# b2 of four dense layers: from a GpSimd add on the residual to a matmul in PSUM

## The chip, the cores and the metric

The kernel runs on one core of a Trainium2 chip. The metric is the device time of one execution in microseconds. The core has TensorE (matmuls and transposes into PSUM), VectorE, ScalarE and GpSimd, each working through its own instruction stream, and SyncE, which issues most DMAs. They meet at semaphores only.

## The reference

The whole program is a small language-model tower over 2048 tokens: an embedding with a decaying memory, four dense layers of width 128, an output head, self-attention, a mixture of eight experts, windowed attention and a second mixture. The change touches only the dense layers:

```python
for i in range(N_LAYERS):                      # 4
    h = _ln(x, cms_ln_g[i], cms_ln_b[i])       # over 128 features
    h = gelu(einsum('bsd,df->bsf', h, cms_W1[i]) + cms_b1[i])    # 128 -> 512
    h = einsum('bsf,fd->bsd', h, cms_W2[i]) + cms_b2[i]          # 512 -> 128
    x = x + h
```

`x` has 2048 rows of 128 and `cms_b2[i]` is one row of 128, the same for every token.

## The kernel before, in words

The 2048 tokens lie as 16 tiles of 128 tokens over the 128 partitions, and four tiles make a group. A step is one layer on one group, so there are 16 steps: `n = 4 i + g` for layer `i` and group `g`. The residual `x` is half of the buffer `stream`; the other half, `xb`, holds the residual with the bias b2 already added.

One step goes round the engines as follows.

- VectorE takes statistics of `x` (lines 995 and 998, four operations each).
- GpSimd makes the reciprocal root from them (`ln_root`, lines 659 and 660). Then it runs `add_b2` (line 667): `xb = x + b2[i]` over 128x512 elements.
- VectorE normalizes `x` into `hn` by four operations, one per tile (line 1007). They need the root, not the sum.
- TensorE transposes `hn` (line 1393), and ScalarE copies the result with gain and shift: as fp16 into `hp` (line 835) and as fp32 into `hT` (line 836).
- VectorE takes the fp16 rest into the low half of `hp` (line 1096).
- TensorE's `up` makes twelve fp16 matmuls of 512 columns. The first four need only the high half of `hp`; before the fifth it waits for the low half. ScalarE applies GELU and writes `gT` in fp32 (line 843).
- TensorE's `down` makes 16 fp32 matmuls of 128x128 on 128 columns into one PSUM bank: four tiles times four pieces of the 512. Every matmul is recorded at line 1387, and each fp32 one appears in the trace as two instructions.
- VectorE adds that bank to `xb` and writes `x` (line 1132).

Which step is where in each engine's stream is written out by hand: `PLAN` sorts all pieces of work by a number, and every engine walks through it. On TensorE the order is `up n`, transposes of `n + 1`, `down n − 1`. On VectorE it is normalizing `n + 2`, the low half of `n + 1`, then the addition of `down n − 1` with the statistics of step `n + 3`. On GpSimd it is the root and the add for `n + 3`. Ahead of the steps come the embedding of the four groups, with which the first steps are interleaved. Single pieces of later work are put between the steps: the fp16 weight pairs of the dense layers (`w1`, lines 1028 and 1029) and of everything behind (`prep`). `prep` 4 and 5 fall at 102 to 107 us.

The embedding (`embedded`) interleaves fp16 and fp32: for each tile one fp16 matmul (`onehot` on `etable`) and one fp32 matmul (`mems` on `w_f`), both 128x128 on 128 columns.

GpSimd sets up constants first, by a row of memsets in `more_constants`, and waits for b2 before its first root. b2 comes as one DMA that repeats the four rows over all partitions (256 KB, line 548).

Two other bias rows are already added by TensorE: `bias_p` holds the upper fp16 half of the bias in partition 0 and the lower in partition 32, zeros between, and the stationary operand is 33 rows of ones (`ones16`).

Of the kernel before, what the change touches and what calls it, by code (L numbers as in the profile page):

```python
# [8 lines left out]
F16 = mybir.dt.float16  # L9
I32 = mybir.dt.int32  # L10
U32 = mybir.dt.uint32
ALU = mybir.AluOpType
# [3 lines left out]
P = 128  # L16
# [41 lines left out]
def build(nc, a, out):  # L58
    NB, S = a["x"].shape
    V, D = a["L0_tok_emb"].shape  # L60
    L, _, FF = a["L0_tok_cms_W1"].shape
    FC = FF // P
# [5 lines left out]
    GT = 4  # L68
# [16 lines left out]
    STEP = [(i, g) for i in range(L) for g in range(NG)]  # L85
    NSTEP = len(STEP)
    AT = {lg: n for n, lg in enumerate(STEP)}
# [59 lines left out]
    with ExitStack() as ctx:  # L147
        def sb(name, shape, dt=F32):
            return ctx.enter_context(nc.sbuf_tensor(name, shape, dt))
# [8 lines left out]
        ones16 = sb("ones16", [P, P], F16)  # L158
# [37 lines left out]
        w1 = sb("w1", [D, L, FF])  # L196
        w1p = sb("w1p", [D, 2, L, FF], F16)
        w2 = sb("w2", [P, L, FC, D])
        b2 = sb("b2", [P, L, D])
        head_w = sb("head_w", [D, W])  # L200
        head_b = sb("head_b", [P, W])
        gate_b = sb("gate_b", [P, E])
# [19 lines left out]
        BR = 33  # L222
# [10 lines left out]
        ln_t = sb("ln_t", [P, 2, GT, D])  # L233
        stream = sb("stream", [P, 2, NT, D])
        x = stream[:, 0, :, :]
        xb = stream[:, 1, :, :]
        hn = sb("hn", [P, NG, GN])
        hT = sb("hT", [P, 2, GN])
        hp = sb("hp", [P, 2, 2, GN], F16)
# [234 lines left out]
        for what, n in PLAN2:  # L474
# [4 lines left out]
            if what == "xnorm":  # L479
# [9 lines left out]
        rows_back = [sem(f"rows_back_{k}") for k in range(XG)]  # L489
        gathered = [sem(f"gathered_{g}") for g in range(NG)]  # L490

        pool_step, ident_ready, const_ready, zeros_ready, xb_ready, rstd_ready, sd_ready, plo_ready, vlo_ready, parts_ready = map(
            sem, ["pool_step", "ident_ready", "const_ready", "zeros_ready", "xb_ready", "rstd_ready", "sd_ready",
                  "plo_ready", "vlo_ready", "parts_ready"])

        dve_step, neg_ready, decay_ready, stats_ready, table_ready, etable_ready, hot_ready, w1_ready, x_ready, hn_ready, hp_ready, prep_ready = map(
            sem, ["dve_step", "neg_ready", "decay_ready", "stats_ready", "table_ready", "etable_ready", "hot_ready", "w1_ready", "x_ready",
                  "hn_ready", "hp_ready", "prep_ready"])
        z0_ready, zs_ready, goh_ready, gd_ready, idx_ready, ye_ready, smx_ready = map(
            sem, ["z0_ready", "zs_ready", "goh_ready", "gd_ready", "idx_ready", "ye_ready", "smx_ready"])  # L500
# [11 lines left out]
        def bm(ap, n):  # L512

            return ap.unsqueeze(1).broadcast_to([ap.shape[0], n, ap.shape[1]])

        def over_partitions(ap, n=P):

            return bass.AP(ap.tensor, ap.offset, [[0, n]] + [list(d) for d in ap.ap])

        def row(ap):  # L520
            return ap.unsqueeze(0)

        def group(g):
            return slice(g * GT, (g + 1) * GT)
# [5 lines left out]
        def _(sp):  # L530
# [14 lines left out]
            sp.dma_start(r_b1[:, :], a["L1_ffn_router_b1"].unsqueeze(1)).then_inc(in_rows, 16)  # L545
            sp.dma_start(w1[:, 0, :], a["L0_tok_cms_W1"][0]).then_inc(in_w1[0], 16)
            sp.dma_start(w2[:, 0, :, :], a["L0_tok_cms_W2"][0].rearrange("(c p) d -> p c d", p=P)).then_inc(in_w2[0], 16)
            sp.dma_start(b2[:, :, :], over_partitions(a["L0_tok_cms_b2"])).then_inc(in_b2, 16)
            for i in range(1, L):
                sp.dma_start(w1[:, i, :], a["L0_tok_cms_W1"][i]).then_inc(in_w1[i], 16)  # L550
                sp.dma_start(w2[:, i, :, :], a["L0_tok_cms_W2"][i].rearrange("(c p) d -> p c d", p=P)).then_inc(in_w2[i], 16)
# [48 lines left out]
        def _(pool):  # L600
# [7 lines left out]
            def signal(ins, s, value):  # L608
                ins.then_inc(s, 1)
                pool.wait_ge(s, value)  # L610
# [9 lines left out]

            signal(nc.gpsimd.memset(keep_mem.rearrange("p (t s) -> p t s", s=P)[:, :, 0:1], 0.0), const_ready, 4)

            signal(nc.gpsimd.memset(zeros, 0.0), zeros_ready, 1)

            def more_constants():
# [28 lines left out]
            def ln_root(key):  # L654

                k = LNS.index(key)
                pool.wait_ge(stats_ready, k + 1)
                eps = EPS * TS16 * TS16 if key[0] == "y" else EPS
                link(nc.gpsimd.tensor_scalar_add(ve[:, k % LB, :], mv[:, k % LB, :, 1], eps))  # L659
                signal(nc.gpsimd.tensor_tensor(rstd[:, k % LB, :], ve[:, k % LB, :], neg_half[:, :], ALU.pow), rstd_ready, k + 1)  # L660

            def add_b2(n):

                i, g = STEP[n]
                k = NEXT.index(n)
                pool.wait_ge(x_ready, k + 1)
                signal(nc.gpsimd.tensor_tensor(xb[:, group(g), :], x[:, group(g), :], bm(b2[:, i, :], GT), ALU.add), xb_ready, k + 1)  # L667

            more_constants()
            pool.wait_ge(in_b2, 16)  # L670
            for what, n in PLAN:
                if what == "embed":
                    ln_root(("y", n))
                if what == "stream":
                    ln_root(("c", AT[0, n]))
                    add_b2(AT[0, n])
                if what == "down" and STEP[n][0] + 1 < L:
                    m = AT[STEP[n][0] + 1, STEP[n][1]]
                    ln_root(("c", m))
                    add_b2(m)  # L680
                if what == "head":
                    ln_root(("a0", n))
                if what == "context":
                    ln_root(("f0", n))
                if what == "zeros":

                    halves = xbuf[0:SLOTS, :].rearrange("(i p k) w -> i p (k w)", i=2, p=P)
                    for i in range(2):
                        nc.gpsimd.dma_start(halves[i], zeros.bitcast(F16)).then_inc(zero_rows, 16)
                if what == "scatter":  # L690
                    pool.wait_ge(zero_rows, 32)

                    pool.wait_ge(idx_ready, n + 1)
                    for t in range(n * GT, (n + 1) * GT):
                        nc.gpsimd.indirect_dma_start(out=xbuf[:, :], out_offset=bass.IndirectOffsetOnAxis(ap=idx_s[:, t:t + 1], axis=0),  # L695
                                                     in_=zs[:, t, :], in_offset=None).then_inc(scattered, 16)
# [285 lines left out]
        def _(dve):  # L982
# [104 lines left out]
            def w1_pair(i):  # L1087
                dve.wait_ge(in_w1[i], 16)
                weight_pair(w1p[:, 0, i, :], w1p[:, 1, i, :], w1[:, i, :], WS16).then_inc(w1_ready, 1)

            def turn_pair(n):

                k = HT.index(("hT", n))
                dve.wait_ge(hi_ready, n + 1)
                turn.wait_read(dve, ("hT", n))
                v.tensor_tensor(hp[:, n % 2, 1, :], hT[:, k % 2, :], hp[:, n % 2, 0, :], ALU.subtract).then_inc(hp_ready, 1)  # L1096
# [30 lines left out]
            def down(n):  # L1127

                i, g = STEP[n]
                dve.wait_ge(outp.filled, outp.number(("o", n)))  # L1130
                dve.wait_ge(xb_ready, NEXT.index(n) + 1)
                v.tensor_tensor(x[:, group(g), :], outp.bank(("o", n))[:, :].rearrange("p (t d) -> p t d", t=GT), xb[:, group(g), :],  # L1132
                                ALU.add).then_inc(x_ready, 1)
                dve.wait_ge(x_ready, NG + n + 1)
                dve.sem_inc(outp.freed["dve"], 1)
                if i + 1 < L:
                    ln_stats(("c", AT[i + 1, g]), lambda j: x[:, g * GT + j, :])
# [55 lines left out]
            for what, n in PLAN:  # L1193
                if what == "memory":
                    memory(n)
                if what == "embed":
                    if outp.at["y", n] == outp.at["y", 0]:
                        dve.wait_ge(in_norm, 32)
                    embed(n)
                if what == "stream":  # L1200
                    stream_in(n)
                if what == "norm":
                    layer_norm(n)
                if what == "w1":
                    w1_pair(n)
                if what == "turn":
                    turn_pair(n)
                if what == "down":
                    down(n)
                if what == "prep":  # L1210
                    prep(n)
                if what == "head":
                    head(n)
                if what == "context":
                    context(n)
                if what == "znorm":
                    attend_norm(n)
                if what == "fnorm":
                    ln_rows(("f0", n))
                if what == "gate":  # L1220
                    gate(n)
                if what == "place":
                    place(n)
# [161 lines left out]
        def _(pe):  # L1385
            def mm(o_, l_, r_, start=True, stop=True):
                return nc.tensor.matmul(o_, l_, r_, start=start, stop=stop)  # L1387
# [73 lines left out]
            def down(n):  # L1461
                i = STEP[n][0]
                key = ("o", n)
                wide.wait_read(pe, ("h", n, FC - 1))
                pe.wait_ge(in_w2[i], 16)
                outp.wait_free(pe, key)
                for j in range(GT):
                    for c in range(FC):
                        last = mm(outp.bank(key)[:, j * D:(j + 1) * D], gT[:, n % 2, c, j * P:(j + 1) * P], w2[:, i, c, :],
                                  start=(c == 0), stop=(c == FC - 1))  # L1470
                last.then_inc(outp.filled, 1)

            def z_turned(key):
# [252 lines left out]
```

## Time and profile before

| | |
|---|---|
| runs | 391.85, 402.04, 393.63 us; median 393.63 |
| profiled execution | 392.09 us, span 390.2 us |
| mean granted TensorE clock | 0.826 |
| TensorE matmuls, weight loads | 272.7 us (70%), 190.8 us (49%) |
| VectorE | 266.0 us (68%) |
| ScalarE | 173.6 us (44%) |
| GpSimd | 168.2 us (43%) |
| chain that ended last | PE 35%, DVE 25%, POOL 13%, ACT 10%, issue 10%, DMA 3% |
| matmuls of the down projection | 512 instructions, 59.9 us |
| the GpSimd adds, line 667 | 16, 20.3 us |

In the profile PE is TensorE, PEld its weight loads, DVE VectorE, ACT ScalarE and POOL GpSimd; SP is SyncE. Busy shares are averages over stages with different limits. The dense layers with the embedding take the time from about 15 to 166 us. The chain of waits follows the end of the kernel back: for each piece of work, what released it. Ends of matmuls are modelled, so distances between starts say more than durations.

### The profile page before, as it was taken

To read this page: it belongs to the slowest core of one execution; us is meant where nothing else is said; L and a number is where in the kernel's file an instruction comes from. 1 tells how busy PE (TensorE), PEld (TensorE's weight loads), DVE (VectorE), ACT (ScalarE), POOL (GpSimd) and SP (SyncE) were. 2 spreads that over 40 slices of the span, in tenths; PEclk is the share of its full clock that TensorE was granted. 3 is DMA by queue.
4 is the path that set the end of the run, shared out by engine and by line. 5 is a ranking of instruction groups with operands and counts; after the bars stand their busy time and mean duration, and the time that the engine had idled before them with its cause. 6 is when DMAs were issued, how large, how long until landed. Compare 5 with 4: busy or idle time off the path is not lost.

```text
span 390.2 us, 6231 instructions
## 1 busy us (share of the span) xinstructions
PE 272.7 (70%) x2005; PEld 190.8 (49%) x2005; DVE 266.0 (68%) x925; ACT 173.6 (44%) x308; POOL 168.2 (43%) x216
## 2 busy tenths in 40 slices
PE   1536588999989999885311970066675797889784
PEld 0322356867757778874311860032343455455533
DVE  1678779688986742579860442668986589876756
ACT  4627145646457464331011320067695884725150
POOL 7233333436424321223673007765866345725140
PEclk9999579999999999985555895558788889968688
DMA  2873000001000000000003022530000000000000
GB/s 62 233 148 88 2 1 0 3 0 69 2 1 2 0 2 0 3 0 1 16 26 80 19 53 20 19 16 0 2 2 1 3 0 2 16 0 13 2 15 13
DMA packets 18917, 9.09 MB, mean 23 GB/s; under 512 B 13653, under 2 KB 17477, under 8 KB 18885
## 3 DMA queue, kind: packets, MB, share of 16 engines
q1 hardware_dynamic: 17558, 7.00, 7.6%
q0 software_dynamic: 1184, 1.71, 4.0%
q8 instruction: 16, 0.26, 0.3%
q14 instruction: 15, 0.12, 0.1%
q10 hardware_dynamic: 144, 0.00, 0.0%
HBM read 6.34 MB, written 2.36 MB: 22 GB/s over the span
## 4 chain that ended last, share of the span: by engine, by line
PE 35%; DVE 25%; POOL 13%; ACT 10%; issue 10%; DMA 3%; SPq 1%; DVEq 0%; POOLq 0%; ACTq 0%
PE bank L1387 31%; POOL rstd L660 5%; DVE st L995 4%; POOL expert_rows L695 4%; DVE hn L1007 3%; ACT gT L897 3%; PE bank L1401 3%; POOL stream L667 2%; DVE mv L998 2%; POOL yg L702 2%; DVE hp L1096 1%; PE bank L1393 1%; DVE stream L1132 1%; DMA yg<-expert_outputs,idx_g 1%; DVE zf L1007 1%
## 5 line engine op out<-in xcount | busy, mean ns | idle before, releaser
L659 POOL TENSOR_SCALAR ve<-mv 128x4 f32<-128x4 f32 x36 | 9.4, 262 | 124.2 <-DVE mv L998 124.2
L843 ACT ACTIVATE gT<-bank,cols 128x512 f32<-128x512 f32 x64 | 39.0, 688 | 50.1 <-PE bank L1387 50.1
L1387 PE MATMUL bank<-w,gT 128*128 128x128 f32 x512 | 59.9, 275 | 0.0
L1387 PEld LDWEIGHTS bank<-w,gT 128*128 128x128 f32 x512 | 58.4, 192 | 0.0
L1387 PE MATMUL bank<-hp,w1p 128*128 128x512 f16 x192 | 49.6, 404 | 8.8 <-DVE hp L1096 8.1
L1007 DVE TENSOR_SCALAR hn<-stream,mv,rstd 128x128 f32<-128x128 f32 x64 | 32.7, 570 | 19.7 <-POOL rstd L660 19.7
L660 POOL TENSOR_TENSOR rstd<-ve,neg_half 128x4 f32<-128x4 f32 x36 | 39.7, 1102 | 3.1 <-POOL ve L659 0.2
L1387 PEld LDWEIGHTS bank<-hp,w1p 128*128 128x128 f16 x192 | 18.7, 102 | 33.4 <-DVE hp L1096 14.3
L767 ACT ACTIVATE zT<-bank 128x512 f16<-128x512 f16 x16 | 9.4, 594 | 55.0 <-PE bank L1401 55.0
L1387 PE MATMUL bank<-gT,qbd 128*128 128x512 f32 x32 | 25.0, 886 | 7.9 <-ACT qbd L767 7.9
L1401 PE MATMUL bank<-ident,zs 128*128 128x128 f16 x64 | 8.2, 272 | 31.5 <-DVE zs L1019 31.5
L702 POOL DMA_INDIRECT yg<-expert_outputs,idx_g x16 | 16.2, 1010 | 29.6 <-DMA expert_outputs<-w1p 25.0
L1401 PE MATMUL bank<-ident,w 128*128 128x128 f16 x148 | 14.8, 254 | 16.9 <-DMA w<-expert_rows 12.7
L767 ACT ACTIVATE w1p<-bank 128x1024 f16<-128x1024 f16 x16 | 16.4, 1022 | 19.9 <-PE bank L1401 19.6
L1401 PEld LDWEIGHTS bank<-ident,w 128*128 128x128 f16 x148 | 11.9, 116 | 25.9 <-DMA w<-expert_rows 12.8
L1401 PEld LDWEIGHTS bank<-ident,zs 128*128 128x128 f16 x64 | 5.7, 123 | 35.4 <-issue 26.0
L730 POOL TENSOR_TENSOR w<-w 128x512 f16<-128x512 f32 x16 | 18.6, 1163 | 8.7 <-ACT w L926 4.2
L723 POOL TENSOR_TENSOR hn<-hn,smx 128x512 f32<-128x512 f32 x16 | 16.8, 1051 | 9.7 <-issue 4.7
L667 POOL TENSOR_TENSOR stream<-stream,b 128x512 f32<-128x512 f32 x16 | 20.3, 1268 | 1.3
L1387 PE MATMUL bank<-x_w,stream 128*128 128x128 f32 x96 | 20.3, 365 | 0.0
L695 POOL DMA_INDIRECT expert_rows<-zs,idx_s x16 | 15.7, 981 | 8.6 <-issue 4.3
L1387 PEld LDWEIGHTS bank<-x_w,stream 128*128 128x128 f32 x96 | 16.4, 252 | 3.9 <-issue 3.9
(225 smaller groups left out, 610.6 us busy)
## 6 DMA issues: line engine op xcount, KB each, us to landing
w<-in_L_tok_cms_W_dram SPq DMA_DIRECT2D x8, 256.0 KB, 7.2
wst<-in_L_ffn_w_dram SPq DMA_DIRECT2D x2, 512.0 KB, 5.3
expert_rows<-yg POOLq DMA_DIRECT2D x2, 320.0 KB, 2.8
w<-expert_rows SPq DMA_DIRECT2D x5, 128.0 KB, 2.5
expert_outputs<-w1p SPq DMA_DIRECT2D x4, 160.0 KB, 2.1
e_w<-in_L_ffn_w_dram SPq DMA_DIRECT2D x8, 64.0 KB, 2.2
out_dram<-w SPq DMA_DIRECT2D x4, 128.0 KB, 2.0
b<-in_L_tok_cms_b_dram SPq DMA_DIRECT2D x1, 256.0 KB, 6.7
```

The source lines that it names most:

```text
L660: signal(nc.gpsimd.tensor_tensor(rstd[:, k % LB, :], ve[:, k % LB, :], neg_half[:, :], ALU.pow), rstd_ready, k + 1)
L667: signal(nc.gpsimd.tensor_tensor(xb[:, group(g), :], x[:, group(g), :], bm(b2[:, i, :], GT), ALU.add), xb_ready, k + 1)
L695: nc.gpsimd.indirect_dma_start(out=xbuf[:, :], out_offset=bass.IndirectOffsetOnAxis(ap=idx_s[:, t:t + 1], axis=0), in_=zs[:, t, :], in_off ...
L702: nc.gpsimd.indirect_dma_start(out=yg[:, t, :], out_offset=None, in_=ybuf[:, :], in_offset=bass.IndirectOffsetOnAxis(ap=idx_g[:, t:t + 1], ...
L723: signal(nc.gpsimd.tensor_tensor(sd[:, t % 2, :, :], sm[:, t % 2, :, :], bc(smx[:, t % 2, :], WS), ALU.subtract), sd_ready, t + 1)
L730: signal(nc.gpsimd.tensor_tensor(pp[:, t % 2, 1, :], pf[:, t % 2, :], pp[:, t % 2, 0, :], ALU.subtract), plo_ready, t + 1)
L767: return nc.scalar.activation(dst, src, ACT.Copy, scale=scale)
L843: nc.scalar.activation(gT[:, n % 2, c, :], wide.bank(("h", n, c))[:, :], ACT.Gelu, scale=1.0 / WS16, bias=cols[:, R_B1 + i * FC + c:R_B1 + ...
L995: last = v.bn_stats(st[:, k % LB, j, :], src(j))
L1007: last = v.tensor_scalar(dst(j), src(j), mv[:, k % LB, j, 0:1], rstd[:, k % LB, j:j + 1], ALU.subtract, ALU.mult)
L1387: return nc.tensor.matmul(o_, l_, r_, start=start, stop=stop)
L1401: last = nc.tensor.transpose(bank[:, j * P:(j + 1) * P], src, ident16[:, :])
```

## The change

b2 is loaded as one row of 4x128 values, twice, into partitions 0 and 32. After the first weight pair VectorE makes `b2p` of it: the fp16 value in partition 0 and the fp16 rest in partition 32; GpSimd has zeroed the 33 rows. In every `down`, TensorE starts each of the four tiles' accumulations with a matmul of 33 rows of ones on `b2p[:, i, :]`, 128 columns. VectorE then adds the bank to `x` in place. `add_b2`, `xb_ready` and GpSimd's wait for b2 are gone.

```diff
+        b2_rows = sb("b2_rows", [33, L, D])
+        b2_hi = sb("b2_hi", [33, L, D], F16)
+        b2p = sb("b2p", [33, L, D], F16)
...
-            sp.dma_start(b2[:, :, :], over_partitions(a["L0_tok_cms_b2"])).then_inc(in_b2, 16)
+            for i in range(2):
+                sp.dma_start(b2_rows[32 * i:32 * i + 1, :, :], row(a["L0_tok_cms_b2"])).then_inc(in_b2, 16)
...
+            signal(nc.gpsimd.memset(b2p[:, :, :], 0.0), b2_zeroed, 1)
             signal(nc.gpsimd.memset(zeros, 0.0), zeros_ready, 1)
...
-                signal(nc.gpsimd.tensor_tensor(xb[:, group(g), :], x[:, group(g), :], bm(b2[:, i, :], GT), ALU.add), xb_ready, k + 1)
...
-            pool.wait_ge(in_b2, 16)
...
+            def b2_pair():
+
+                dve.wait_ge(in_b2, 32)
+                dve.wait_ge(b2_zeroed, 1)
+                v.tensor_copy(b2p[0:1, :, :], b2_rows[0:1, :, :])
+                link(v.tensor_copy(b2_hi[32:33, :, :], b2_rows[32:33, :, :]))
+                v.tensor_tensor(b2p[32:33, :, :], b2_rows[32:33, :, :], b2_hi[32:33, :, :], ALU.subtract).then_inc(b2_ready, 1)
...
-                dve.wait_ge(xb_ready, NEXT.index(n) + 1)
-                v.tensor_tensor(x[:, group(g), :], outp.bank(("o", n))[:, :].rearrange("p (t d) -> p t d", t=GT), xb[:, group(g), :],
+                v.tensor_tensor(x[:, group(g), :], outp.bank(("o", n))[:, :].rearrange("p (t d) -> p t d", t=GT), x[:, group(g), :],
                                 ALU.add).then_inc(x_ready, 1)
...
                 if what == "w1":
                     w1_pair(n)
+                    if n == 0:
+                        b2_pair()
...
+                pe.wait_ge(b2_ready, 1)
                 outp.wait_free(pe, key)
                 for j in range(GT):
+                    b = outp.bank(key)[:, j * D:(j + 1) * D]
+                    mm(b, ones16[0:BR, :], b2p[:, i, :], stop=False)
                     for c in range(FC):
-                        last = mm(outp.bank(key)[:, j * D:(j + 1) * D], gT[:, n % 2, c, j * P:(j + 1) * P], w2[:, i, c, :],
-                                  start=(c == 0), stop=(c == FC - 1))
+                        last = mm(b, gT[:, n % 2, c, j * P:(j + 1) * P], w2[:, i, c, :], start=False, stop=(c == FC - 1))
                 last.then_inc(outp.filled, 1)
```

## Rows read from the trace of the kernel before

**Rows 1.** Chain of waits, in order of time: start us, us, what

```profile
10.32 1.35 DVE table L1045
...
84.20 1.28 POOL stream L667
85.48 0.84 DVE hn L1007 x3
...
112.25 6.16 PE bank L1387 x44
...
118.85 6.16 PE bank L1387 x44
```

**Rows 2.** Timeline: start us, us, engine, line, operation, out<-in, idle before

```profile
84.23 2.09 DVE L1007 TENSOR_SCALAR hn<-stream,mv,rstd 128x128 f32<-128x128 f32 x4 [0.70 <-POOL rstd L660]
...
91.08 2.16 DVE L1007 TENSOR_SCALAR hn<-stream,mv,rstd 128x128 f32<-128x128 f32 x4 [0.93 <-POOL rstd L660]
...
104.97 1.26 POOL L667 TENSOR_TENSOR stream<-stream,b 128x512 f32<-128x512 f32 x1
105.02 1.24 DVE L1029 SCALAR_TENSOR_TENSOR r_w2p<-r_w,r_w2p 64x6 f16<-64x6 f32 x1
...
108.14 1.11 DVE L1007 TENSOR_SCALAR hn<-stream,mv,rstd 128x128 f32<-128x128 f32 x4
```

**Rows 3.** Groups by form: busy us, mean ns, idle before and its releaser

```profile
L1007 DVE TENSOR_SCALAR hn<-stream,mv,rstd 128x128 f32<-128x128 f32 x64 | 32.7, 570 | 19.7 <-POOL rstd L660 19.7
```

**Rows 4.** Timeline of GpSimd's constants

```profile
7.08 0.47 POOL L646 MEMSET bias_p<- 33x448 f16 x1
...
9.56 2.02 POOL L650 MEMSET vz<- 128x2304 f16 x1
```

**Rows 5.** Timeline of VectorE, the one-partition bias rows

```profile
107.18 0.35 DVE L1122 TENSOR_SCALAR bias_hi<-bias_rows 1x384 f16<-1x384 f32 x1
...
107.56 0.55 DVE L1123 SCALAR_TENSOR_TENSOR bias_p<-bias_rows,bias_hi 1x384 f16<-1x384 f32 x1
```

**Rows 6.** Timeline of TensorE, the embedding and one step of the layers

```profile
35.53 0.22 PE L1387 MATMUL bank<-etable,onehot 128*128 128x128 f16 x1
...
35.86 0.22 PE L1387 MATMUL bank<-etable,onehot 128*128 128x128 f16 x1
...
118.69 3.74 PE L1387 MATMUL bank<-w,gT 128*128 128x128 f32 x32
122.26 2.75 PE L1387 MATMUL bank<-hp,w1p 128*128 128x512 f16 x12
124.85 0.60 PE L1393 MATMUL bank<-ident,hn 128*128 128x128 f32 x4
```

**Rows 7.** Timeline: the first down projection, low halves, small work at 106.57 us

```profile
53.67 3.74 PE L1387 MATMUL bank<-w,gT 128*128 128x128 f32 x32
...
58.66 0.68 DVE L1096 TENSOR_TENSOR hp<-hT,hp 128x512 f16<-128x512 f32 x1
...
59.39 1.90 PE L1387 MATMUL bank<-hp,w1p 128*128 128x512 f16 x8 [1.13 <-DVE hp L1096]
...
100.82 1.90 PE L1387 MATMUL bank<-hp,w1p 128*128 128x512 f16 x8
...
106.57 0.45 PE L1393 MATMUL bank<-ident,qkv_rows 128*64 128x128 f32 x2
...
107.23 1.04 PE L1387 MATMUL bank<-hp,w1p 128*128 128x512 f16 x4
...
109.92 1.90 PE L1387 MATMUL bank<-hp,w1p 128*128 128x512 f16 x8 [1.65 <-DVE hp L1096]
```

**Rows 8.** Windows (busy of each engine, PEclk after POOL), and a late timeline row

```profile
45.00:48.00 3.00, 0.00 (x0) 0.00 (x0) 1.38 (x5) 0.00 (x0) 2.33 (x3) 0.50 0.00 0
...
52.00:53.00 1.00, 1.00 (x4) 0.38 (x2) 0.46 (x3) 0.69 (x1) 0.47 (x1) 0.50 0.03 8
53.00:54.00 1.00, 1.00 (x8) 0.90 (x7) 0.97 (x5) 0.66 (x2) 0.00 (x0) 0.82 0.00 0
...
366.00:370.00 4.00, 4.00 (x15) 2.93 (x15) 2.80 (x10) 0.00 (x0) 1.27 (x2) 0.50 0.00 0
...
366.57 1.65 PE L1387 MATMUL bank<-x_w,stream 128*128 128x128 f32 x6
```

More of the change, by code:

```diff
@@ L198, in build @@
         w2 = sb("w2", [P, L, FC, D])
-        b2 = sb("b2", [P, L, D])
+        b2_rows = sb("b2_rows", [33, L, D])
+        b2_hi = sb("b2_hi", [33, L, D], F16)
+        b2p = sb("b2p", [33, L, D], F16)
         head_w = sb("head_w", [D, W])
@@ L235, in build @@
         x = stream[:, 0, :, :]
-        xb = stream[:, 1, :, :]
         hn = sb("hn", [P, NG, GN])
@@ L490, in build @@
         gathered = [sem(f"gathered_{g}") for g in range(NG)]
-        pool_step, ident_ready, const_ready, zeros_ready, xb_ready, rstd_ready, sd_ready, plo_ready, vlo_ready, parts_ready = map(
-            sem, ["pool_step", "ident_ready", "const_ready", "zeros_ready", "xb_ready", "rstd_ready", "sd_ready",
+        pool_step, ident_ready, const_ready, zeros_ready, b2_zeroed, rstd_ready, sd_ready, plo_ready, vlo_ready, parts_ready = map(
+            sem, ["pool_step", "ident_ready", "const_ready", "zeros_ready", "b2_zeroed", "rstd_ready", "sd_ready",
                   "plo_ready", "vlo_ready", "parts_ready"])
-        dve_step, neg_ready, decay_ready, stats_ready, table_ready, etable_ready, hot_ready, w1_ready, x_ready, hn_ready, hp_ready, prep_ready = map(
-            sem, ["dve_step", "neg_ready", "decay_ready", "stats_ready", "table_ready", "etable_ready", "hot_ready", "w1_ready", "x_ready",
+        dve_step, neg_ready, decay_ready, stats_ready, table_ready, etable_ready, hot_ready, w1_ready, b2_ready, x_ready, hn_ready, hp_ready, prep_ready = map(
+            sem, ["dve_step", "neg_ready", "decay_ready", "stats_ready", "table_ready", "etable_ready", "hot_ready", "w1_ready", "b2_ready", "x_ready",
                   "hn_ready", "hp_ready", "prep_ready"])
@@ L660, in ln_root @@
                 signal(nc.gpsimd.tensor_tensor(rstd[:, k % LB, :], ve[:, k % LB, :], neg_half[:, :], ALU.pow), rstd_ready, k + 1)
[L662 to L666, printed above, removed]
-                signal(nc.gpsimd.tensor_tensor(xb[:, group(g), :], x[:, group(g), :], bm(b2[:, i, :], GT), ALU.add), xb_ready, k + 1)
             more_constants()
-            pool.wait_ge(in_b2, 16)
             for what, n in PLAN:
@@ L675, in _ @@
                     ln_root(("c", AT[0, n]))
-                    add_b2(AT[0, n])
                 if what == "down" and STEP[n][0] + 1 < L:
-                    m = AT[STEP[n][0] + 1, STEP[n][1]]
-                    ln_root(("c", m))
-                    add_b2(m)
+                    ln_root(("c", AT[STEP[n][0] + 1, STEP[n][1]]))
                 if what == "head":
```

## The prediction

> **What bounds the kernel now.** I read the chain of waits first, since it says which engine the end hangs on; then the timeline of the dense-layer stage; then groups by form and a few windows. The chain changes hands at 110 us. Until then each dense step ends on VectorE and GpSimd: the chain runs through the GpSimd add of line 667 and, behind it, the last three of VectorE's four normalizing operations. From 110 to 155 us it runs through TensorE alone, one step every 118.85 − 112.25 = 6.60 us [rows 1].
>
> The reader should see why the add is on the chain at all. The add and the four operations of line 1007 do not depend on one another, yet the four take 2.09 and 2.16 us when the add runs beside them and 1.11 us in the one place where it does not [rows 2]. One has finished before the add starts; the other three wait for it. That is 1.0 us per add. The group agrees: 64 such operations of 570 ns, 2.28 us for four as the view counts them [rows 3], and there are 16 adds like that of 84.20 us. The same happened once to another VectorE operation, a 64x6 one that took 1.24 us beside an add [rows 2]. So the change frees VectorE of about 16 us. The question is how much of it TensorE lets through.
>
> **The parts.**
>
> *Memset of 33x512 fp16 on GpSimd, near the start.* A 33x448 one took 0.47 us, so 0.53 us, and with its link 0.55. GpSimd itself has slack there, but its 2.02 us memset at 9.56 us holds back the VectorE operation of line 1045, which took 1.35 us and is on the chain [rows 1, 4]. That memset moves 0.55 later and so does the end of line 1045. Bounds 0 and 0.6; I take +0.55. The Trainium skill (SBUF — State Buffer, "Who interferes with whom") says that whichever of the two engines issues first holds the shared ports for the whole instruction; by that rule, which speaks against the change here, the 0.55 is passed on whole, and the trace agrees (1.35 us, over when the memset ended).
>
> *b2_pair on VectorE, behind the first weight pair.* Three one-partition operations over 512 elements. Over 384 elements the like took 0.35 and 0.55 us [rows 5]; scaled by 512/384: 0.46, 0.46 and 0.73, less overlap at the joints of about 0.2, so 1.45 us. VectorE has no idle time there, so all of it delays what follows. Bounds 1.25 (unscaled) and 1.65; I take +1.45.
>
> *The DMAs.* SyncE issues two one-row transfers for one broadcast: some tenths of a microsecond on a queue nobody waits for there, and less data in flight. The rows are wanted only behind the first weight pair, a microsecond and more after VectorE's first normalizing. GpSimd's wait for b2 goes too; there it waits for VectorE's statistics anyway. I count nothing; that waiting is the cover, and without it these would cost the two issues, some 0.6 us.
>
> *The adds removed.* The adds of groups 0, 1 and 2 lie before the second dense step's low half on VectorE, which is busy throughout: −3.0 there. The fourth gives −1.0 more before the third.
>
> *The matmuls added.* Four fp16 matmuls of 128 columns per step. The nearest rows are the embedding's: each fp16 128-column matmul stands between fp32 ones just as here, and a pair repeats every 35.86 − 35.53 = 0.33 us. A bare fp32 matmul in the layers takes (122.26 − 118.69)/16 = 0.223 us [rows 6]. The difference, 0.107 us, is the price, so 0.43 per step. The 512-column fp16 matmuls run at (124.85 − 122.26)/12 = 0.216 us, that is 0.054 per 128 columns with a new stationary operand each time: the lower bound, four for 0.22, if the load hides. The upper bound is twice the price, 0.86, what half the clock would make of it.
> The Trainium skill (TensorE: Matmul & The Clock Gate, "Back-to-back issue gap") gives about 81 ns a matmul for a sustained stream of loads and matmuls of 128 columns. As an estimate from that page the step would gain 0.32 and the sum below would end 1.7 us lower; no run here shows 81 ns.
>
> **The sum**, along TensorE's steps:
> - Second step's low half: +0.55 + 1.45 − 3.0 = −1.0. The first down projection starts at 53.67 − 1.0 = 52.67 [rows 7] and takes 122.26 − 118.69 = 3.57 and 0.43 more, to 56.67; four 512-column matmuls (0.87) bring TensorE to 57.54. VectorE's low half for the third step, before at 58.66 with TensorE starting on it at 59.39, now comes at 56.66 and would let it start at 57.39 [rows 7]. So TensorE is now the later: 57.54, which is −1.85.
> - Six steps from there took 100.82 − 59.39 = 41.43 us, 6.91 each. VectorE's own round was 6.85 us at 84 to 91 us [rows 2] and falls by 1.0 to 5.85; TensorE's becomes 6.60 + 0.43 = 7.03. So the bound changes engine and the step gets longer, not shorter: 42.18 us, now at 99.72, −1.10.
> - The next step, 9.10 us [rows 7], waited for VectorE with its weight preparation. VectorE's needs fall by 1.0 (the 64x6 operation) and its down step starts about 0.6 earlier against TensorE, so 7.5; TensorE needs 7.03 plus 0.65 of small TensorE work between 106.57 and 107.23 [rows 7], so 7.68. Now at 107.40, −2.52. This is the largest gain, and the cover is thin: 0.2 us.
> - Eight down projections follow, all on TensorE's path: 8 × 0.43 = +3.44. Net +0.92 us.
>
> Behind the layers nothing of the change is left and I carry the shift to the end. 392.09 + 0.9 = 393.0 us for the profiled execution's own time (span 390.2 and 1.9 around it). The median of the runs shown, 393.63, is 1.5 above it, with 391.85 the lowest; I put half of that on top: **393.8 us**.
>
> What each stall turns into: VectorE's stall goes, and next it waits for TensorE's down projection; its slack is over 1 us a step, so GpSimd's root, 1.0 to 1.5 us, is off the path as well.
>
> **The rivals.**
>
> *The load hides.* TensorE pays 0.054 a matmul. Sixteen steps times 0.21 less is 3.4, of which VectorE's 57.39 and 7.5 take back about 0.2: 390.6. For it: the 512-column matmuls show loads hidden. Against: the embedding's rows, with the very mixture, don't. The page named above would put it between the two.
>
> *TensorE doesn't notice them at all,* and the layers shorten as far as 6.60 a step and VectorE allow: −5.5 against the forecast, 388.3. Nothing in the trace supports it but free slots that I can't see.
>
> *Slower: the clock comes back too late.* TensorE's granted clock is 0.50 (1.2 GHz) at 52 to 53 us, after it did nothing from 45 to 48 while VectorE worked, and returns to 2.4 GHz around 53, just as the first down projection starts [rows 8]. This projection now starts 1.0 us earlier. If the clock returns no earlier and waits beyond the whole projection, its 16 fp32 matmuls take 1.65/3 = 0.55 us each, as three did at 1.2 GHz late in the kernel [rows 8], instead of 3.74/16 = 0.23 [rows 6], and the four fp16 twice their price: 5.1 + 0.4 = +5.5, 399.3. It decides from a return later than 53.2; one between costs part. Half of a second projection on top would pass 2%. For it: the idle time before is of VectorE's making and b2_pair delays the work ahead of it. Against: the idle time ends sooner, not later.
>
> *The change doesn't free VectorE.* If the 2.1 us were not the add's doing, both new costs stay: +2.0 at the third step, +0.7 over the six (7.03 for 6.91), +3.4 at the end: +6.1, 399.0. The 1.11 us row speaks against it.
>
> **How the numbers follow.** Forecast 0.62 (its own range 392 to 395.5), the load hides 0.14, unnoticed 0.05, clock 0.10, VectorE not freed 0.05, unseen things either way 0.04. The range 389.5 to 399.4 takes in all but the unnoticed case, the tails and what is unseen. Two per cent, about what a measurement of this kernel can tell from no change, is 7.9 us: faster than 385.8 needs more than free matmuls give, 0.03; slower than 401.5 needs the clock rival twice over or two rivals together, 0.07; within, 0.90.
>
> **What would show it.** VectorE's line 1007 group falls from 32.7 to about 18 us. The chain of the layers goes over to TensorE from about 57 us on. TensorE's steps are 7.0 us apart from there to the end of the layers (6.8 if the load hides). TensorE reaches the low half of the step after weight preparation near 107.4 instead of 109.9. Line 1045 ends near 12.2. It is wrong if the step stays at 6.6, if line 1007 keeps its 2.1 us for four, or if the clock in the window from 53 to 57 us is 0.50.

## The result, and the profile after

The changed kernel is slower: 1.039 times the time of the kernel before, with a 95% interval of 1.036 to 1.043 (median of ten runs 413.39 us, lowest 407.02; the kernel before beside it 397.83, lowest 391.39). The forecast of no change was wrong, and its range, which ended at 399.4, did not hold the time. Ratios leave out disturbed executions, and the profiled one of the changed kernel (423.06 us, span 421.3) is disturbed behind the layers, so for the shift of the whole I use a second profile of the same kernel (407.8 us, span 406.1).

The head of the page of the changed kernel, its chain by engine, and two groups (busy us, mean ns):

```profile
span 421.3 us, 6335 instructions
...
PE 307.2 (73%) x2069; PEld 211.7 (50%) x2069; DVE 252.7 (60%) x928; ACT 173.9 (41%) x308; POOL 149.0 (35%) x201
...
PE 54%; DVE 17%; ACT 9%; POOL 8%; issue 7%; DMA 3%; SPq 1%; DVEq 0%; ACTq 0%; POOLq 0%
...
L1388 PE MATMUL bank<-w,gT 128*128 128x128 f32 x512 | 76.2, 293 | 0.0
...
L999 DVE TENSOR_SCALAR hn<-stream,mv,rstd 128x128 f32<-128x128 f32 x64 | 17.9, 343 | 20.7 <-POOL rstd L663 20.6
```

VectorE and GpSimd did become lighter, as intended: VectorE from 266.0 to 252.7 us and GpSimd from 168.2 to 149.0. The normalizing group fell from 32.7 [rows 3] to 17.9 us. TensorE became heavier. Its share of the chain rose from 35% to 54%. The 512 records of the down projection's fp32 matmuls rose from 59.9 to 76.2 us (74.1 in the second profile), although nothing in them was changed.

The chain of waits shows the new owner of the layers, from 50 us on:

```profile
61.66 7.58 PE bank L1388 x48
69.24 0.44 PE bank L1394 x4
69.67 7.58 PE bank L1388 x48
```

In these rows `x48` is one step's twelve 512-column matmuls, its 32 fp32 records and its four b2 matmuls. One step is 7.58 + 0.44 = 8.02 us of TensorE without a gap; before, it was 6.60 where TensorE alone set it [rows 1]. The timeline inside one down projection shows where the difference sits. Each fp32 matmul counts twice, so one tile is a b2 matmul and eight records:

```profile
126.37 0.09 PEld L1388 LDWEIGHTS bank<-b2p,ones 33*128 33x128 f16 x1 [0.17 <-ACT gT L835]
126.37 0.23 PE L1388 MATMUL bank<-b2p,ones 33*128 33x128 f16 x1
126.53 0.97 PEld L1388 LDWEIGHTS bank<-w,gT 128*128 128x128 f32 x8
126.53 1.16 PE L1388 MATMUL bank<-w,gT 128*128 128x128 f32 x8
127.61 0.09 PEld L1388 LDWEIGHTS bank<-b2p,ones 33*128 33x128 f16 x1
127.62 0.23 PE L1388 MATMUL bank<-b2p,ones 33*128 33x128 f16 x1
```

A tile takes 127.62 − 126.37 = 1.25 us. Four fp32 matmuls alone take 3.57/4 = 0.89 [rows 6]. So the added matmul costs 0.354 us and not 0.107, and 16 steps of four make 22.7 us of TensorE time. The rows also show how: the weight load of the b2 matmul and the matmul start together (127.61 and 127.62), and so do the next fp32 load and its matmul (both 126.53). Neither load starts ahead of its own matmul.

### The profile page after: what moved, and what is told of

It reads as the page before. It is cut to its first block, busy times and chain, and to the rows that moved or that the text cites. A ratio compares the mean times of both kernels' runs of the same rounds, so it can differ in the third digit from the quotient of the medians.

```text
span 421.3 us, 6335 instructions
## 1 busy us (share of the span) xinstructions
PE 307.2 (73%) x2069; PEld 211.7 (50%) x2069; DVE 252.7 (60%) x928; ACT 173.9 (41%) x308; POOL 149.0 (35%) x201
## 4 chain that ended last, share of the span: by engine, by line
PE 54%; DVE 17%; ACT 9%; POOL 8%; issue 7%; DMA 3%; SPq 1%; DVEq 0%; ACTq 0%; POOLq 0%
PE bank L1388 49%; POOL expert_rows L687 3%; PE bank L1402 3%; ACT gT L889 3%; PE bank L1394 2%; POOL rstd L663 2%; DVE st L987 2%; POOL yg L694 2%; DVE zf L999 1%; DMA yg<-expert_outputs,idx_g 1%; DVE mv L990 1%; ACT w L917 1%; DVE zs L1011 1%; ACT w L918 1%; DVE stream L1069 1%
## 5 line engine op out<-in xcount | busy, mean ns | idle before, releaser
L1388 PE MATMUL bank<-w,gT 128*128 128x128 f32 x512 | 76.2, 293 | 0.0
L1388 PEld LDWEIGHTS bank<-w,gT 128*128 128x128 f32 x512 | 63.8, 196 | 4.4
L1388 PE MATMUL bank<-hp,w1p 128*128 128x512 f16 x192 | 48.7, 405 | 7.8 <-DVE hp L1096 7.8
L1131 DVE TENSOR_TENSOR stream<-bank,stream 128x512 f32<-128x512 f32 x16 | 11.1, 691 | 35.0 <-PE bank L1388 35.0
L999 DVE TENSOR_SCALAR hn<-stream,mv,rstd 128x128 f32<-128x128 f32 x64 | 17.9, 343 | 20.7 <-POOL rstd L663 20.6
L694 POOL DMA_INDIRECT yg<-expert_outputs,idx_g x16 | 15.8, 990 | 41.1 <-DMA expert_outputs<-w1p 36.5
L1402 PE MATMUL bank<-ident,w 128*128 128x128 f16 x148 | 16.0, 268 | 16.8 <-DMA w<-expert_rows 12.8
L1402 PEld LDWEIGHTS bank<-ident,w 128*128 128x128 f16 x148 | 13.0, 124 | 25.8 <-DMA w<-expert_rows 12.9
L715 POOL TENSOR_TENSOR hn<-hn,smx 128x512 f32<-128x512 f32 x16 | 16.8, 1050 | 9.1 <-issue 4.7
L1388 PEld LDWEIGHTS bank<-e_w,hm 128*128 128x128 f32 (+1 forms) x96 | 18.1, 292 | 3.1 <-issue 1.8
L1388 PE MATMUL bank<-e_w,hm 128*128 128x64 f32 (+1 forms) x96 | 19.4, 388 | 0.0
```

The source lines that it names most:

```text
L694: nc.gpsimd.indirect_dma_start(out=yg[:, t, :], out_offset=None, in_=ybuf[:, :], in_offset=bass.IndirectOffsetOnAxis(ap=idx_g[:, t:t + 1], ...
L715: signal(nc.gpsimd.tensor_tensor(sd[:, t % 2, :, :], sm[:, t % 2, :, :], bc(smx[:, t % 2, :], WS), ALU.subtract), sd_ready, t + 1)
L999: last = v.tensor_scalar(dst(j), src(j), mv[:, k % LB, j, 0:1], rstd[:, k % LB, j:j + 1], ALU.subtract, ALU.mult)
L1402: last = nc.tensor.transpose(bank[:, j * P:(j + 1) * P], src, ident16[:, :])
```

## The experiments

The theory was that an operand of 33 rows between operands of 128 rows exposes the weight loads. The rivals were that any fifth matmul per tile costs this much, that the time goes with the removed GpSimd add (a stream on VectorE, a wait on `b2_ready`, a lost overlap), and that the clock is to blame.

**The same matmul with 128 rows** instead of 33; the rows beyond the two are zeros.

```diff
-        b2p = sb("b2p", [33, L, D], F16)
+        b2p = sb("b2p", [P, L, D], F16)
...
-                    mm(b, ones16[0:BR, :], b2p[:, i, :], stop=False)
+                    mm(b, ones16[:, :], b2p[:, i, :], stop=False)
```

> The b2 matmul of each tile uses all 128 rows (ones, and b2p with zeros in the rows that carry nothing) in place of 33; all else as in the changed kernel. The changed kernel's step is 8.01 us, 1.41 more than 6.60, so 0.354 us for each added matmul and what it does to its neighbours. Theory A (the shape: a weight load isn't taken ahead across a change between 33 and 128 rows, so it lies bare before and behind the matmul): a step of 6.60 + 4 x 0.107 = 7.03 us as the embedding's pairs have it, and a time within 1% of the kernel before (ratio 1.00). Theory B (any fp16 matmul ahead of fp32 ones in this bank costs that, by type or by the way the accumulation is opened): a step of 8.0 us and a ratio of 1.04, as with 33 rows.

Measured: 1.009 times before (0.999 to 1.020). The timeline of TensorE and its loads in this kernel:

```profile
60.73 0.22 PE L1388 MATMUL bank<-b2p,ones 128*128 128x128 f16 x1
60.73 0.97 PEld L1388 LDWEIGHTS bank<-w,gT 128*128 128x128 f32 x8
60.79 1.11 PE L1388 MATMUL bank<-w,gT 128*128 128x128 f32 x8
61.62 0.10 PEld L1388 LDWEIGHTS bank<-b2p,ones 128*128 128x128 f16 x1
61.73 0.22 PE L1388 MATMUL bank<-b2p,ones 128*128 128x128 f16 x1
```

Now the b2 load starts 0.11 us ahead of its matmul, and the fp32 load 0.06 ahead of its own. A tile is 61.73 − 60.73 = 1.00 us, which is 0.107 more than without b2: exactly the price forecast. The step is 7.04 us (forecast 7.03). Same number of instructions, same columns, same engines, 0.25 us less for each matmul. These 0.25 us lie at the two changes of the operand: from the b2 matmul to the first fp32 one it is 0.06 us here and 0.16 in the changed kernel, and from there to the next b2 matmul 0.94 and 1.09. One weight load takes about 0.1. So the rows fit two bare loads; that nothing else pauses TensorE there is not shown. Of the 3.9% this form gives back about three. The rest of the forecast was near, too: the last up projection starts at 150.29, against 149.10 before, so +1.2 us. That is 0.3% of the time; what the ratio has above it is not clear of noise.

**The b2 matmuls left out.** This kernel computes the layers without b2.

```diff
-                    mm(b, ones16[0:BR, :], b2p[:, i, :], stop=False)
...
-                        last = mm(b, gT[:, n % 2, c, j * P:(j + 1) * P], w2[:, i, c, :], start=False, stop=(c == FC - 1))
+                        last = mm(b, gT[:, n % 2, c, j * P:(j + 1) * P], w2[:, i, c, :], start=(c == 0), stop=(c == FC - 1))
```

> Leaves b2 out: the changed kernel without its b2 matmuls (b2p is still made). Both theories: the whole loss is the 64 matmuls' time on TensorE. The step goes to 6.60 us, VectorE's four normalizing operations keep 1.1 us, and the time is 5 to 6 us under the kernel before (ratio 0.986). If part of the loss has another source (b2_pair, the in-place addition, a clock that falls elsewhere), the ratio stays at or above 1.00.

Measured: 0.988 (0.980 to 0.996), step 6.60 us. All that the change did to the other engines stays in this kernel, and it is a gain. So the loss comes with the 64 matmuls and with nothing else of the change.

**Both: the GpSimd add kept, and 33-row matmuls of zeros added** to the kernel before. They add nothing to the sum. Of the edit, the lines on TensorE:

```diff
+                pe.wait_ge(b2_zeroed, 1)
...
+                    mm(b, ones16[0:BR, :], b2p[:, i, :], stop=False)
```

> The kernel before with GpSimd's add kept, and the 33-row matmuls of the changed kernel beside it, adding rows of zeros. It has the new cost and no relief of VectorE. If TensorE alone sets the layers in the changed kernel, the relief is worth nothing from the third step on: step 8.01 us here too, VectorE's four normalizing operations back at 2.1 us, and a ratio of 1.04 to 1.05, at most 3 us over the changed kernel for the start. If the relief pays along the layers, the step is over 8.3 us and the ratio 1.06 or more.

Measured: 1.038 (1.018 to 1.059). The group of the normalizing and two steps of the timeline:

```profile
L1009 DVE TENSOR_SCALAR hn<-stream,mv,rstd 128x128 f32<-128x128 f32 x64 | 32.7, 570 | 19.7 <-POOL rstd L662 19.7
```

```profile
119.63 0.23 PE L1389 MATMUL bank<-b2p,ones 33*128 33x128 f16 x1
...
124.52 2.75 PE L1389 MATMUL bank<-hp,w1p 128*128 128x512 f16 x12
...
132.53 2.75 PE L1389 MATMUL bank<-hp,w1p 128*128 128x512 f16 x12
```

VectorE is held up by the add as before (32.7 us, 570 ns), and the step is 132.53 − 124.52 = 8.01 us, the same as in the changed kernel. With such a step it no longer matters whether VectorE is relieved: its own round of 6.85 us [rows 2] fits under 8.01. The removed add was worth at most the 1 to 2 us at the start of the layers: the last up projection starts at 165.02 us here, at 163.75 and 163.03 in the two profiles of the changed kernel.

**One matmul of 512 columns and 128 rows per bank** in place of four of 128 columns.

```diff
+                mm(bank.rearrange("p (t d) -> p t d", t=GT), ones16[:, :], bm(b2p[:, i, :], GT), stop=False)
...
-                    mm(b, ones16[0:BR, :], b2p[:, i, :], stop=False)
...
```

> One matmul of 128 rows and 512 columns adds b2 to all four tiles at once (the row repeated over the tiles), in place of four of 33 rows and 128 columns. Theory A: 0.216 us a step, as the 512-column fp16 matmuls of the up projection cost; step 6.82 us, ratio 0.993. Theory B: the opening is paid once instead of four times, 0.216 plus about 0.2 to 0.3; step 7.0 to 7.1 us, ratio 1.00.

Measured: 0.999 (0.994 to 1.005), so nothing gained against before, though the layers are shorter. The timeline:

```profile
118.80 2.75 PE L1388 MATMUL bank<-hp,w1p 128*128 128x512 f16 x12
...
121.82 0.38 PE L1388 MATMUL bank<-b2p,ones 128*128 128x512 f16 x1
...
125.61 2.75 PE L1388 MATMUL bank<-hp,w1p 128*128 128x512 f16 x12
```

The step is 125.61 − 118.80 = 6.81 us: b2 now costs 0.21 per step, half of what the forecast gave it. The last up projection starts at 146.49, which is 2.6 us earlier than before. The first gather of the experts, however, is 2.3 us later (189.85 against 187.51). What lies between, in this kernel and then in the kernel before:

```profile
159.49 1.97 PE L1388 MATMUL bank<-head_w,hT 128*128 128x64 f32 x8
...
161.68 5.11 PE L1388 MATMUL bank<-w,gT 128*128 128x128 f32 x32
...
160.00:165.00 5.00, 5.00 (x26) 4.91 (x26) 1.74 (x11) 0.20 (x1) 1.27 (x2) 0.54 0.00 0
```

```profile
161.12 1.10 PE L1387 MATMUL bank<-head_w,hT 128*128 128x64 f32 x8
...
160.00:165.00 5.00, 4.96 (x42) 4.84 (x43) 2.53 (x16) 1.88 (x2) 1.70 (x4) 1.00 0.02 5
```

The last number but two of a window is the granted clock: 0.54 against 1.00 in the same 5 us. The same eight head matmuls take 1.97 us instead of 1.10, and the last down projection 5.11 instead of 3.79. Of the 4.9 us between the lead and the lag, 3.5 are gone by the end of this down projection (166.79 against 165.85), in a stretch at the lower clock. The other 1.4 come after it; from 170 to 175 us the clock is 0.64 against 0.78.

It takes neither this form nor an earlier arrival to get the lower clock. The kernel before with its bias rows widened (below) ends the layers as the kernel before does, and yet:

```profile
149.13 2.75 PE L1387 MATMUL bank<-hp,w1p 128*128 128x512 f16 x12
...
160.00:165.00 5.00, 4.94 (x22) 4.71 (x23) 2.03 (x11) 1.89 (x3) 1.26 (x2) 0.53 0.02 3
```

Its first gather comes at 189.81, 2.3 us late as well. And of two profiles of the moved add (below), which end the layers earlier still, one has the full clock here and the other does not. So one profile says little of a change in this stretch.

**How many rows it takes.** Three forms, one execution each; the step length in the trace is the measurement, not the time. First, the four 33-row matmuls together at the head of the bank:

```diff
                 for j in range(GT):
+                    mm(outp.bank(key)[:, j * D:(j + 1) * D], ones16[0:BR, :], b2p[:, i, :], start=(j == 0), stop=False)
+                for j in range(GT):
                     b = outp.bank(key)[:, j * D:(j + 1) * D]
-                    mm(b, ones16[0:BR, :], b2p[:, i, :], stop=False)
...
```

> The changed kernel's four 33-row matmuls of a step stand together ahead of the 16 fp32 ones, each with a weight load of its own. Theory A (the load lies bare only where the row count changes): one excursion of 0.354 and three at about 0.107, so a step of 7.25 to 7.3 us. If every 33-row matmul cost 0.35 by itself, wherever it stands, the step stays at 8.0 us.

Then 64 rows, and 97 rows, each left in its place ahead of every tile:

```diff
-                    mm(b, ones16[0:BR, :], b2p[:, i, :], stop=False)
+                    mm(b, ones16[0:64, :], b2p[:, i, :], stop=False)      # the other kernel: 0:97
```

> As the changed kernel, with 64 rows of ones and of b2p in place of 33. If what counts is that part of the array's rows is left out, step 8.0 us as with 33. If what counts is that 33 is no whole number of 32-row strips, 7.03 us as with 128.

> As the changed kernel, with 97 rows: not 128, yet reaching into the last 32 rows. If what counts is which 32-row strips of the array an operand reaches, it behaves as 128 rows: step 7.03 us. If any row count other than the neighbours' costs, 8.0 us.

Measured: steps of 7.12, 8.01 and 7.04 us. The timelines of the grouped form, of 64 rows and of 97 rows:

```profile
118.05 0.39 PE L1388 MATMUL bank<-b2p,ones 33*128 33x128 f16 x4
118.37 3.84 PE L1388 MATMUL bank<-w,gT 128*128 128x128 f32 x32
122.05 2.75 PE L1388 MATMUL bank<-hp,w1p 128*128 128x512 f16 x12
...
129.17 1.03 PE L1388 MATMUL bank<-hp,w1p 128*128 128x512 f16 x4
```

```profile
126.13 0.23 PE L1388 MATMUL bank<-b2p,ones 64*128 64x128 f16 x1
127.38 0.23 PE L1388 MATMUL bank<-b2p,ones 64*128 64x128 f16 x1
```

```profile
125.48 0.22 PE L1388 MATMUL bank<-b2p,ones 97*128 97x128 f16 x1
126.48 0.22 PE L1388 MATMUL bank<-b2p,ones 97*128 97x128 f16 x1
```

Sixty-four rows are as bad as 33 (1.25 us per tile), 97 as good as 128 (1.00). So it isn't the two rows that carry data, and it doesn't fall gradually with the row count. It is a step somewhere between 64 and 97; 97 is the first of these counts that reaches into all four strips of 32 partitions, but no count between 64 and 97 was run, so that the strips decide is not shown. The grouped form pays the bare loads once on entering and leaving the group, 0.354, and 0.055 for each of the other three, as loads between equal shapes are hidden: 0.52 in all, 7.12 us a step. I had expected 7.25 to 7.3, a small miss.

The load itself isn't longer in the 33-row form: 0.09 us against 0.10. The Trainium skill (TensorE: Matmul & The Clock Gate, "LDWEIGHTS (loading the stationary operand)") says that its time goes by columns and not by rows; the trace agrees. The Trainium skill (TensorE: Matmul & The Clock Gate, "The mechanism") says, of what it saw in traces, that a load overlaps a running matmul only where the two use different row groups; a sentence above that one also lets a load into the background weight buffer run ahead, and no trace here shows which buffer a load goes to. Taken by itself, the rule on row groups is not what these runs show: loads between operands of 97 or 128 rows are hidden, loads between operands of 33 rows are too, and loads where 33 or 64 rows meet 128 are bare. The measurement decides.

**Another way to relieve VectorE: the GpSimd add moved, b2 not put on TensorE.** The kernel before, with each add issued only when VectorE has finished the normalizing and low half beside which it used to run (one of the first adds waits for the normalizing alone).

```diff
...
-                if what == "down" and STEP[n][0] + 1 < L:
-                    m = AT[STEP[n][0] + 1, STEP[n][1]]
-                    ln_root(("c", m))
-                    add_b2(m)
+                if what == "down":
+                    m = n + NG
+                    if m <= NSTEP:
+                        pool.wait_ge(hp_ready, n + 3)
+                        add_b2(m - 1)
+                    if m < NSTEP:
+                        ln_root(("c", m))
```

> The kernel before, with GpSimd's add kept but moved: it waits until VectorE's low half is done (in the start for the first, third and fourth step's add the same way, for the second until the normalizing is done), so that it runs beside VectorE's addition from PSUM and its statistics, and the root for the next step comes after it. If the add hurts only where it meets VectorE's normalizing operations: those take 1.1 us, the step is 6.60 us from the first down projection on, the time is 5 to 7 us under the kernel before (ratio 0.985). If it blocks whatever VectorE does beside it, or if the root now comes too late: ratio 1.00 or more.

> The moved add once more, for a narrower interval: 0.983 to 0.989 by the first three rounds, since the layers end 6 us earlier and nothing behind is changed.

Measured: 0.986 (0.974 to 0.999), and the second time, with more executions, 0.984 (0.979 to 0.989). The timeline of the second:

```profile
94.30 1.11 DVE L1018 TENSOR_SCALAR hn<-stream,mv,rstd 128x128 f32<-128x128 f32 x4 [0.94 <-POOL rstd L660]
95.34 0.68 DVE L1107 TENSOR_TENSOR hp<-hT,hp 128x512 f16<-128x512 f32 x1
96.15 1.27 POOL L667 TENSOR_TENSOR stream<-stream,b 128x512 f32<-128x512 f32 x1 [1.88 <-issue]
...
96.65 0.69 DVE L1143 TENSOR_TENSOR stream<-bank,stream 128x512 f32<-128x512 f32 x1 [0.63 <-PE bank L1398]
```

The four normalizing operations take 1.11 us instead of 2.1 [rows 2]. The add now runs under VectorE's addition from PSUM, which starts in its middle and takes its usual 0.69 us. From 63 us on the step is 6.60 us, but for three that take 7.26, 6.84 and 7.04; the last of these, with the first work for the head in it, is as long in the kernel before. The relief that the change wanted is to be had by moving a wait, with no instruction added on TensorE.

**The other 33-row operands of this kernel.** `bias_p` is used with 33 rows in the attention and feed-forward stages. It is widened to 128 rows of which the rest are zeros: once in the kernel with the moved add, once in the kernel before.

```diff
-        bias_p = sb("bias_p", [BR, BN], F16)
+        bias_p = sb("bias_p", [P, BN], F16)
...
-                        mm(b, ones16[0:BR, :], bias_p[:, 0:W], stop=False)
+                        mm(b, ones16[:, :], bias_p[:, 0:W], stop=False)
```

> The moved add, and the bias matmuls that the kernel has had all along (projection and third expert matrix, 32 of them with 33 rows) widened to 128 rows with zeros. If strips left out cost there what they cost in the layers (0.2 to 0.25 us each at 2.4 GHz, about twice that at 1.2), the 16 of the third matrix lie largely on TensorE's path: 3 to 5 us less than the moved add alone, ratio to the kernel before 0.975 to 0.98. If they are covered there by waits: 0.985, as the moved add alone.

> The kernel before with only the 32 bias matmuls widened from 33 to 128 rows. Same step of the layers (6.6 to 6.9 us). If strips left out cost at those places: 3 to 5 us less, ratio 0.988 to 0.992; the 33x384 matmul to the next tile's then takes less than 2.00 us at 1.2 GHz. If covered: 1.00.

Measured: 0.979 (0.973 to 0.985) together, the lowest ratio of the study, though its interval overlaps that of the moved add alone, and 0.988 (0.982 to 0.994) by itself. The two gains do not add up in full (0.984 × 0.988 = 0.972), but the intervals are too wide to make something of it. The bias matmuls in the kernel before, and in the moved and widened one:

```profile
294.75 0.20 PE L1387 MATMUL bank<-bias_p,ones 33*128 33x64 f16 x1 [1.51 <-ACT zT L767]
294.88 0.23 PE L1387 MATMUL bank<-wp,zT 128*128 128x64 f16 x2
295.04 0.20 PE L1387 MATMUL bank<-bias_p,ones 33*128 33x64 f16 x1
...
366.14 0.50 PE L1387 MATMUL bank<-bias_p,ones 33*128 33x384 f16 x1
...
368.15 0.50 PE L1387 MATMUL bank<-bias_p,ones 33*128 33x384 f16 x1
```

```profile
364.77 0.19 PE L1398 MATMUL bank<-bias_p,ones 128*128 128x64 f16 x1
...
364.86 0.19 PE L1398 MATMUL bank<-bias_p,ones 128*128 128x64 f16 x1
...
366.65 0.53 PE L1398 MATMUL bank<-bias_p,ones 128*128 128x384 f16 x1
...
368.25 0.53 PE L1398 MATMUL bank<-bias_p,ones 128*128 128x384 f16 x1
```

A tile with one bias and two 64-column matmuls goes from 0.29 to 0.09 us, and one with 384 columns, at 1.2 GHz in both traces, from 2.01 to 1.60.

**The changed kernel once more**, unchanged, for a second profile.

> The changed kernel once more, beside the others on one chip: ratio 1.036 to 1.043, step 8.01 us.

Measured: 1.044 (1.035 to 1.054), step 8.01 us. Its first gather of the experts stands beside that of the kernel before:

```profile
203.26 1.12 POOL L687 DMA_INDIRECT expert_rows<-zs,idx_s  x1 [4.05 <-DVE idx_s L1190]
```

```profile
187.51 1.13 POOL L695 DMA_INDIRECT expert_rows<-zs,idx_s  x1 [4.06 <-DVE idx_s L1191]
```

It is 15.75 us later, and 3.9% of some 395 us is 15.4: all of the loss has happened by then. It has happened in the layers: this profile's last up projection, at 163.03 us, is already 13.9 us behind, and the last two down projections add the rest. Both profiles set side by side here have the full clock from 155 to 165 us.

## Why the prediction was wrong

The step that failed is the price of the added matmuls, "The difference, 0.107 us, is the price, so 0.43 per step". It measured 0.354 each and 1.42 per step. Its upper bound, 0.86, did not hold either. The price came from the embedding's pairs [rows 6], which have 128 rows. They match the b2 matmul by type, by columns and by neighbours, and not by rows. The trace of before had 33-row matmuls too, the bias ones shown above: one of these with two full-row matmuls of 64 columns took 0.29 us, against 0.09 for three full-row ones in the widened kernel. The prediction rests on the row that was like in columns and neighbours, and doesn't mention those of the right row count.

The rest, by its steps; the profile of the changed kernel is meant unless another is named.

- *Memset:* right. Line 1045, now 1037, ends at 10.31 + 1.89 = 12.20 us, 0.53 later (forecast 0.55).
- *b2_pair:* right. Three operations of 0.41, 0.42 and 0.68 us that follow one another from 28.27 to 29.86: 1.59 (forecast 1.45).
- *The adds removed:* right. The group fell to 17.9 us, and four operations take 1.11. One reading behind it was wrong, at no cost: "One has finished before the add starts; the other three wait for it". In the kernel before the add starts at 84.20 us, and the first of the four operations is the one that is held:

```profile
84.23 1.32 DVE L1007 TENSOR_SCALAR hn<-stream,mv,rstd 128x128 f32<-128x128 f32 x1 [0.70 <-POOL rstd L660]
```

  It ends within 0.1 us of the add, and the other three, of 0.33 us each, come behind it. At 91.08 us it starts 0.04 us ahead of its add and is held all the same, for 1.39 us. Either way the add costs 1.0 us.
- *Second step's low half:* close. TensorE resumes at 48.92 us, 0.8 earlier than before (forecast 1.0).
- *First down projection:* it starts at 53.30 us, and at 52.86 in the second profile (forecast 52.67), and takes 5.17 and 4.89 us instead of 4.00. Four times the error in the matmul's price is 0.99; 0.89 of it shows here, in the second profile, and the first b2 matmul starts that little later after the transposes (0.53 us in a later step, 0.44 before).
- *VectorE's stall goes, TensorE becomes the bound:* right, and for more than was wanted. From the third step on no low half is waited for.
- *Six steps:* 8.01 × 6 = 48.1 us instead of 42.18. In the second profile the low half goes from 58.62 to 106.70; before it was 59.39 to 100.82 [rows 7]. The forecast lead of 1.85 was 0.77, and the next one of 1.10 became a lag of 5.9.
- *The step of 9.10 us [rows 7]:* 8.67 (forecast 7.68), again four times the error. The lag is 5.45; a lead of 2.52 was forecast.
- *Eight down projections:* + 11.4 instead of +3.44. Six steps later the last up projection lags by 163.03 − 149.10 = 13.9 us = 5.45 + 6 × 1.41; the last two bring it to the 15.75 measured, about 1 less than their full price.

Put 1.42 in place of 0.43 into the same sum. Each of the 16 down projections lies on TensorE's path, so it ends 16 × 0.99 = 15.8 higher, at +16.8 us, with +15.75 measured. On the way it gives shifts of −0.86, +5.8 and +5.4 at the three marks above, where −0.77, +5.9 and +5.45 were measured. So the structure of the sum was right and one term was mis-sized. The 128-row form shows the same from the other side: with the price as forecast, the last up projection lags by 1.2 us.

*The clock rival* happened in a small part. The windows of the changed kernel from 53 to 54 and from 54 to 57 us:

```profile
53.00:54.00 1.00, 1.00 (x5) 0.58 (x4) 0.97 (x7) 0.83 (x2) 0.00 (x0) 0.50 0.00 0
54.00:57.00 3.00, 3.00 (x24) 2.63 (x24) 1.38 (x8) 0.86 (x2) 1.27 (x2) 1.00 0.00 0
```

The granted clock is 0.50 until 54 us and 1.00 behind it. Of the down projection only the first of the four tiles was slow: it took 1.53 us (53.30 to 54.83) instead of 1.25. The transposes just ahead of it were slow as well. In the second profile the clock is back within 52 to 53 us, and its up projection starts at 57.75 and not at 58.47. That is worth 0.7 us, not 5.5. *The load hides* and *TensorE doesn't notice them* were wrong in direction: the load is barer than in the forecast. *VectorE not freed* is refuted by the group at 17.9 us, and the kernel that keeps the add shows that it would have made no difference.

## What to carry to other kernels

Price an added matmul from one whose stationary operand has the same rows between neighbours of the same rows. A 33- or 64-row operand between 128-row ones cost 0.354 us where 97 or 128 rows cost 0.107, so fill the operand up with zeros, or put the short ones together. Where an engine is slowed by another's instruction beside it, try first to move that instruction. Here this gave 1.6%, while putting the work on the engine that was next in line for the bound lost 3.9%.

## What the runs showed of the hardware that was not expected

- **Rows of the stationary operand.** At full clock and 128 columns, an added fp16 matmul between fp32 ones costs 0.354 us with 33 and 64 rows and 0.107 with 97 and 128. With four in a row, each after the first costs 0.055.
- **The granted clock around 160 us.** It was 1.00 in the kernel before and, between 155 and 160 us, in the moved and widened one; it was 0.54 in the form with one 512-column matmul, 0.53 in the kernel before with wide bias rows, and 0.53 (155 to 160 us) in the second profile of the moved add, where the last down projection took 5.62 us and not 3.79. The first profile of that same kernel shows 3.79, and its first gather comes at 181.46 us against 184.68. So two executions of one program differ by 3.2 us in this stage alone, and that much of what a shorter stage wins can be lost in the next. What decides it is open.
